# One attention stage of a long fused kernel, rewritten: an unrolled pipeline on 64-row halves, biases moved out of the matmuls, batch norm sums in six parts

### Which function is being tuned?

```python
h = h + _L1_attn_ref(_layernorm(h), W_qk, b_qk, W_v, b_v, gamma, beta)

def _L1_attn_ref(feature, W_qk, b_qk, W_v, b_v, gamma, beta):
    QK = jnp.einsum('bnd,kde->bkne', feature, W_qk) + b_qk[None, :, None, :]
    value = jnp.einsum('bnd,de->bne', feature, W_v) + b_v
    query, key = QK[:, 0], QK[:, 1]
    sm = jax.nn.softmax(key, axis=1)                  # over the tokens
    lam = jnp.einsum('bnd,bne->bde', sm, value)       # 64 x 64 for each sample
    mean = jnp.mean(lam, axis=(0, 2), keepdims=True)
    var = jnp.var(lam, axis=(0, 2), keepdims=True)    # over all samples
    bn = (lam - mean) * jax.lax.rsqrt(var + 1e-5)
    bn = bn * gamma[None, :, None] + beta[None, :, None]
    return jnp.einsum('bnd,bde->bne', query, bn)
```

### What does the change do?

The two hardware loops become straight code, and the first becomes a pipeline in which each engine works on several groups at once: the projection of group i + 1 is issued ahead of the transposes of group i, and the tiles between the engines exist twice. Two samples of 64 features are transposed together into the two 64-row halves of the partitions, and one 128-column weight gives keys in the lower half and queries in the upper. The biases leave the matmuls: VectorE adds that of the keys, ScalarE that of the queries, GpSimd that of the values, onto `lam`. The sum of the exponentials comes out of the product, as a 65th column. Layer norm works on batches of 1, 1, 2, 4, 4 and 4 groups. The batch norm's sums are taken in six parts and then combined, five of the six parts inside the first loop. In the second loop the queries are read where they lie, and the products go to two banks in turn.

```diff
+    BATCHES = ((0, 1), (1, 2), (2, 4), (4, 8), (8, 12), (12, 16))
+    PARTS = ((0, 4), (4, 8), (8, 12), (12, 14), (14, 15), (15, 16))
+    SCALED = ((0, 1), (1, 4), (4, 8), (8, 12), (12, 16))
+    NORM_AT = {0: (3, 3), 1: (3, 2), 2: (4, 2), 3: (4, 1), 4: (4, 1), 5: (4, 1), 6: (5, 2), 7: (5, 1), 8: (5, 1), 9: (5, 1)}
+    ROOT_AT = {-1: 2, 1: 3, 4: 4, 8: 5}
+    PART_AT = {4: (0, 1), 5: (0, 1), 6: (0, 1), 7: (0, 1), 8: (1, 1), 9: (1, 1), 10: (1, 1), 11: (1, 1),
+               12: (2, 2), 13: (2, 2), 14: (3, 4), 15: (4, 4)}
+    NP, MOST = len(PARTS), 16
...
-        misc, QK, VB, EB, LB, OB = psum
-        norm = Norm(ctx, nc, "l1n")
...
+        misc, EB, LB = [ctx.enter_context(nc.psum_tensor(f"l1_ps{k}", [128, 512], F32)) for k in range(3)]
+        KQ, VB = [ctx.enter_context(nc.psum_tensor(f"l1_{name}", [128, 2, 512], F32)) for name in ("kq", "vb")]
+        OB = (misc, EB)
...
+        st, xc, sq = sb("st", [T, 4, MOST]), sb("xc", [T, MOST, E]), sb("sq", [T, MOST, E])
+        xn, xt = sb("xn", [T, S, E]), sb("xt", [128, 2, 2, T])
+        ek, etok, vtok = sb("ek", [E, 2, 2, 2, T]), sb("etok", [T, 2, G, E]), sb("vtok", [T, 2, G, E + 1])
+        top, den = sb("top", [E, 2, 2]), sb("den", [128, G])
+        qall, lam, dev = sb("qall", [128, NG, TG]), sb("lam", [128, S, E]), sb("dev", [128, MOST, E])
...
+            def turn(n):
+                pe.wait_ge(xn_ready, batch_of(n) + 1)
+                if n >= 1:
+                    pe.wait_ge(xt_ready, n)
+                for j in range(2):
+                    mm = pe.transpose(misc[:, T * j:T * j + T],
+                                      xn[:, G * n + 2 * j:G * n + 2 * j + 2, :].rearrange("t s e -> t (s e)"), ident[0:T, 0:T])
+                mm.then_inc(turned, 1)
...
+            def keys_queries(n):
+                pe.wait_ge(xt_ready, n + 1)
+                if n >= 1:
+                    pe.wait_ge(e_in, n)
+                    pe.wait_ge(q_ready, n)
+                for h in range(2):
+                    mm = pe.matmul(KQ[:, h, 0:2 * T], wkq[half(h), :],
+                                   xt[half(h), n % 2].rearrange("p j t -> p (j t)"), start=True, stop=True)
+                mm.then_inc(kq_done, 1)
...
+                    mm = pe.matmul(VB[0:T, s % 2, E * (s // 2):E * (s // 2) + E], xt[half(s), n % 2, s // 2, :], wv[half(s), :], start=True, stop=True)
...
+                    mm = pe.matmul(LB[HI, (E + 1) * s:(E + 1) * s + E + 1], etok[:, n % 2, s, :], vtok[:, n % 2, s, :],
+                                   start=True, stop=True, skip_group_check=True)
...
+            def output(n):
+                pe.wait_ge(scaled, next(p for p, (first, end) in enumerate(SCALED) if first <= n < end) + 1)
+                if n >= 2:
+                    pe.wait_ge(h_done, n - 1)
                 for s in range(G):
-                    mm = pe.matmul(OB[0:T, E * s:E * s + E], qg[:, T * s:T * s + T],
-                                   lam[:, bass.ds(G * n + s, 1), :], start=True, stop=True)
+                    mm = pe.matmul(OB[n % 2][0:T, E * s:E * s + E], qall[HI, n, T * place(s):T * place(s) + T], lam[HI, G * n + s, :],
+                                   start=True, stop=True)
...
+            turn(0)
+            keys_queries(0)
+            values(0)
+            turn(1)
+            for i in range(NG):
+                if live(i + 1):
+                    keys_queries(i + 1)
+                turn_keys(i)
+                if live(i + 2):
+                    turn(i + 2)
+                if live(i + 1):
+                    values(i + 1)
+                contexts(i)
+            pe.wait_ge(q_ready, NG)
+            for n in range(NG):
+                output(n)
...
+            def deviation(b):
+                size_b = G * (BATCHES[b][1] - BATCHES[b][0])
+                act.wait_ge(var_ready, b + 1)
+                act.activation(st[:, 3, 0:size_b], st[:, 2, 0:size_b], ACT.Sqrt).then_inc(std_ready, 1)
...
+                act.activation(qall[HI, n, :].rearrange("p (h t) -> p h t", h=2), KQ[HI, :, 0:2 * T], ACT.Identity, bias=bkq[HI, 0:1]).then_inc(q_ready, 1)
...
+            deviation(0)
+            copy_turned(0)
+            deviation(1)
+            act.wait_ge(consts_in, 16 * len(consts))
+            copy_queries(0)
+            copy_values(0)
+            copy_turned(1)
+            exponential(0)
+            deviation(ROOT_AT[-1])
+            for i in range(NG):
+                if live(i + 1):
+                    copy_queries(i + 1)
+                copy_keys(i)
+                if live(i + 2):
+                    copy_turned(i + 2)
+                if live(i + 1):
+                    copy_values(i + 1)
+                    exponential(i + 1)
+                if i in ROOT_AT:
+                    deviation(ROOT_AT[i])
             act.wait_ge(bvar_ready, 1)
+            act.activation(bn[HI, 3:4], bn[HI, 2:3], ACT.Sqrt).then_inc(bstd_ready, 1)
...
+        @block.gpsimd
+        def _(pool):
+            pool.wait_ge(consts_in, 16 * len(consts))
+            for n in range(NG):
+                now = lam[HI, G * n:G * n + G, :]
+                pool.wait_ge(lam_read, n + 1)
+                pool.tensor_tensor(now, now, bv[HI].unsqueeze(1).to_broadcast([E, G, E]), ALU.add).then_inc(lam_ready, 1)
...
+            def normalise(b):
+                first, end = G * BATCHES[b][0], G * BATCHES[b][1]
+                m = end - first
+                x, c, q = H[:, first:end, :], xc[:, 0:m], sq[:, 0:m]
+                chain(dve.tensor_reduce(st[:, 0, 0:m], x, AX.X, ALU.add))
+                chain(dve.tensor_scalar(st[:, 0, 0:m], st[:, 0, 0:m], 1.0 / E, None, ALU.mult))
+                yield
+                chain(dve.tensor_tensor(c, x, over(st[:, 0, 0:m], E), ALU.subtract))
+                yield
+                chain(dve.tensor_tensor(q, c, c, ALU.mult))
+                yield
+                chain(dve.tensor_reduce(st[:, 1, 0:m], q, AX.X, ALU.add))
+                dve.tensor_scalar(st[:, 2, 0:m], st[:, 1, 0:m], 1.0 / E, EPS, ALU.mult, ALU.add).then_inc(var_ready, 1)
+                yield
+                dve.wait_ge(std_ready, b + 1)
+                chain(dve.reciprocal(st[:, 1, 0:m], st[:, 3, 0:m]))
+                dve.tensor_tensor(xn[:, first:end, 0:E], c, over(st[:, 1, 0:m], E), ALU.mult).then_inc(xn_ready, 1)
+                dve.wait_ge(xn_ready, b + 1)
+                yield
...
+            def below_top(n):
+                keys = KQ[LO, :, 0:2 * T].rearrange("p h (j t) -> p h j t", j=2)
+                dve.wait_ge(kq_done, n + 1)
+                chain(dve.tensor_reduce(top[:], keys, AX.X, ALU.max))
+                chain(dve.tensor_scalar(top[:], top[:], bkq[LO, 0:1], None, ALU.add))
+                dve.scalar_tensor_tensor(ek[:, n % 2], keys, bkq[LO, 0:1], top[:].unsqueeze(3).to_broadcast([E, 2, 2, T]), ALU.add, ALU.subtract
+                                         ).then_inc(e_in, 1)
+
+            def divide(n):
+                dve.wait_ge(lam_done, n + 1)
+                sums = LB[HI, 0:G * (E + 1)].rearrange("p (s e) -> p s e", s=G)
+                chain(dve.reciprocal(den[HI], sums[:, :, E]))
+                dve.tensor_tensor(lam[HI, G * n:G * n + G, :], sums[:, :, 0:E], over(den[HI], E), ALU.mult
+                                  ).then_inc(lam_read, 1)
+                dve.wait_ge(lam_read, n + 1)
+
+            def part_moments(p):
+                first, end = G * PARTS[p][0], G * PARTS[p][1]
+                dve.wait_ge(lam_ready, PARTS[p][1])
+                x = lam[HI, first:end, :].rearrange("p s e -> p (s e)")
+                c = dev[HI, 0:end - first, :].rearrange("p s e -> p (s e)")
+                chain(dve.tensor_reduce(total[HI, p:p + 1], x, AX.X, ALU.add))
+                chain(dve.tensor_scalar(mean[HI, p:p + 1], total[HI, p:p + 1], 1.0 / (E * (end - first)), None, ALU.mult))
+                yield
+                chain(dve.tensor_scalar(c, x, mean[HI, p:p + 1], None, ALU.subtract))
+                yield
+                chain(dve.tensor_tensor(c, c, c, ALU.mult))
+                yield
+                chain(dve.tensor_reduce(spread[HI, 0, p:p + 1], c, AX.X, ALU.add))
+                yield
...
+            running, parts = {}, {}
+            for i in range(NG):
+                if i >= 1:
+                    divide(i - 1)
+                if live(i + 1):
+                    below_top(i + 1)
+                if i in NORM_AT:
+                    b, count = NORM_AT[i]
+                    now = running.setdefault(b, normalise(b))
+                    for _ in range(count):
+                        next(now)
+                if i in PART_AT:
+                    p, count = PART_AT[i]
+                    now = parts.setdefault(p, part_moments(p))
+                    for _ in range(count):
+                        next(now)
+            divide(NG - 1)
+            for _ in part_moments(NP - 1):
+                pass
+
+            each = 1.0 / (S * E)
```

(155 more changed lines are left out.)

### What does the profiler show before the change?

How to read it: one execution, slowest core, us unless ns; L and a number is a source line. 1 busy time by engine, 2 the same in 40 slices (tenths; PEclk the granted TensorE clock), 3 DMA queues, 4 the chain that set the end, 5 groups by cost and what they waited for, 6 DMA issues and landing times. The chain is left out here.

```text
span 9817.6 us, 168484 instructions
## 1 busy us (share of the span) xinstructions
PE 9032.9 (92%) x62410; PEld 5326.6 (54%) x62410; DVE 5117.5 (52%) x13004; ACT 4389.2 (45%) x8749; POOL 1285.6 (13%) x1700
## 2 busy tenths in 40 slices
PE   6999999999999998758788759999999999999998
PEld 4555545555544365434564645666666666666665
DVE  2233222222233365545335977777777777777764
ACT  2222222222223275534443645555555555555554
POOL 1111111111100022401000220111111111111110
PEclk7788999999999999859997879999999999999998
DMA  6677797888856502301000014444444444444442
GB/s 167 166 193 197 193 258 208 231 230 211 229 141 164 143 2 50 64 14 37 16 2 5 3 33 111 112 110 109 108 109 109 109 109 108 108 108 108 109 118 63
DMA packets 783514, 1144.95 MB, mean 117 GB/s; under 512 B 132868, under 2 KB 558456, under 8 KB 758872
## 3 DMA queue, kind: packets, MB, share of 16 engines
q1 hardware_dynamic: 731640, 956.00, 39.2%
q0 software_dynamic: 51072, 178.29, 4.9%
HBM read 783.42 MB, written 199.49 MB: 100 GB/s over the span
## 5 line engine op out<-in xcount | busy, mean ns | idle before, releaser
L2771 PE MATMUL pk_kv<-pk_wt,pk_table 128*128 128x384 f32 x8192 | 2978.7, 485 | 0.0
L3164 DVE SCALAR_TENSOR_TENSOR pk_wt<-pk_sc,pk_ex 128x768 f32<-128x768 f32 x2048 | 1956.3, 956 | 1090.6 <-ACT pk_ex L2937 1076.1
L2937 ACT ACTIVATE pk_ex<-pk_sc,pk_shift 128x768 f32<-128x768 f32 x2048 | 1835.1, 900 | 1097.8 <-PE pk_sc L2759 1097.7
L2771 PEld LDWEIGHTS pk_kv<-pk_wt,pk_table 128*128 128x128 f32 x8192 | 1493.2, 189 | 686.1
L657 ACT ACTIVATE ft_vtmp<-ft_pa,ft_conv_b 128x512 f32<-128x512 f32 x512 | 352.3, 688 | 1928.7 <-PE ft_pa L545 1928.7
L538 PE MATMUL ft_pa<-ft_img,ft_conv_w 96*32 96x504 f32 (+1 forms) x9216 | 1118.3, 621 | 1.5 <-DMA ft_img<-ft_acts_scratch 1.5
L2759 PE MATMUL pk_sc<-pk_stack,pk_sel 96*128 96x384 bf16 x4096 | 1008.1, 327 | 1.4 <-DVE pk_wt L3164 1.3
L769 DVE SCALAR_TENSOR_TENSOR ft_anew<-ft_vtmp 128x512 f32<-128x512 f32 x512 | 354.6, 693 | 864.3 <-ACT ft_vtmp L657 817.7
L2759 PEld LDWEIGHTS pk_sc<-pk_stack,pk_sel 96*128 96x128 bf16 x4096 | 376.2, 99 | 576.5 <-issue 313.2
L538 PEld LDWEIGHTS ft_pa<-ft_img,ft_conv_w 96*32 96x32 f32 x9216 | 269.2, 113 | 618.3 <-issue 546.0
L545 PE MATMUL ft_pa<-ft_inv_w,ft_zt 128*128 128x256 f32 x2048 | 601.7, 419 | 0.0
(11 more groups left out here) (480 smaller groups left out, 12334.5 us busy)
## 6 DMA issues: line engine op xcount, KB each, us to landing
ft_img<-ft_acts_scratch SPq DMA_DIRECT2D x1152, 256.0 KB
pk_table<-in_pk_table_dram SPq DMA_DIRECT2D x128, 2048.0 KB, 9.6
pk_stack<-pk_piece SPq DMA_DIRECT2D x3072, 48.0 KB, 2.2
ft_acts_scratch<-ft_anew POOLq DMA_DIRECT2D x192, 512.0 KB, 7.3
ft_img<-in_x_dram SPq DMA_DIRECT2D x128, 432.0 KB
ft_lines_scratch<-ft_y POOLq DMA_DIRECT2D x200, 256.0 KB, 6.2
ft_y<-ft_lines_scratch SPq DMA_DIRECT2D x400, 128.0 KB, 6.4
f_share<-f_share_scratch SPq DMA_DIRECT2D x32, 768.0 KB, 7.8
```

The source lines that it names most:

```text
L2771: mm = pe.matmul(KV[u][:, 0:TG], table[:, u, 2 * c + k, :], wt[:, g % 3, k, :], start=(c == 0 and k == 0), stop=(c == STEPS - 1 and k == 1))
L2937: act.activation(ex[:, g % 2], SC[g % 2][:, :, 0:TG], ACT.Exp, bias=shift[:]).then_inc(ex_ready, 1)
L3164: dve.scalar_tensor_tensor(wt[:, g % 3], SC[g % 2][:, :, 0:TG], 0.0, ex[:, g % 2], ALU.is_ge, ALU.mult).then_inc(wt_ready, 1)
```

### How fast was the old version?

| | before |
|---|---|
| time, median of 3 executions | 9822.56 us (9800.98 to 9827.01) |
| the profiled execution: its own time, its span | 9819.42 us, 9817.6 us |
| TensorE clock granted, mean of the span | 0.923 |
| TensorE clock granted in slice 18 of 40 of the span (4172 to 4417 us) | 0.5 |
| first transpose of the stage | 4136.27 us |
| last `lam` of the first loop starts | 4295.17 us |
| first product of the second loop | 4315.07 us |

### What happened to the run time?

New time over old: 0.9886, so faster.

The kernel after takes 9693.9 us, the median of 3 executions (9692.07 to 9724.7), against 9822.56 us before: a ratio of 0.9886 with an interval of 0.9856 to 0.9916. Timed once more, with 4 executions against 7 of the kernel before, it took 9705.99 against 9835.96 us, a ratio of 0.9861 (0.9833 to 0.9889).

A forecast was written before the change was run, and what follows sets the result against it. The prediction held the first loop bound by a chain of hand-overs, then by TensorE's work once pipelined. Savings of 71, 13, 14 and 3 us sum to 101: 9822.6 - 101 = 9721.6 us, forecast 9722, range 9695 to 9748 us.

The forecast's parts named there:

- The first loop: First loop of the attention stage: 5.3 to 5.6 us a group, 88 us instead of 159, 71 us less.
- the pace: First loop: TensorE's own work sets it at 5.3 us a group, granted clock 0.5, VectorE close behind.
- TensorE's term: First loop, per group: keys with queries 1.54 us, values 1.54, exponentials' transposes 0.66, product 1.11, input transposes 0.45; 5.3 us.
- Behind the loop: After the first loop: VectorE's sums over `lam`, with one part left, small steps and one root, 6 us; 13 us less.
- The second loop: Second loop: a group falls from 2.42 us, waiting for the query copy, to the products' own 1.53 us; 14 us less.
- The start: Stage start: layer norm ahead of the constants and the missing block of semaphore starts give 3 us.
- Table loads: ScalarE, first loop: two loads a group at 1283 ns each, to shrink to a few around the roots.
- The slower side: First loop: straight code or fixed waits hold groups over 13 us, loop 55 us more, total 9848 us; slower: chance 0.02.

### Why was the prediction right, and where a step of it missed?

The forecast was 9722 us, 101 us less; measured were 129 and 130 us less by the medians, with 9693.9 us a microsecond below the low end of the range given. The second median, 9705.99 us, lies inside the range. The direction held, and the stage that was changed saved 110.2 us where its terms were forecast at 101. The rest of the difference, some 20 us, lies outside the stage, where untouched stages scatter by tens of microseconds; its cause stays open.

**The main cause.** The first loop before was a chain of steps, each waiting for the one before it: one group in 9.92 us with every engine idle in turn, TensorE, the fullest, busy for 71% of the time (106.3 of the 148.8 us from the first `lam` to the last). Now a group takes 4.50 us. With the new instructions put back into the old order, so that no group overlaps the next, it took 7.05 us and the stage 154.3 us. So of the stage's 110.2 us (227.5 to 117.3), 37.0 us are the overlap of groups, and 73.2 us are what came shorter: 43 us (15 groups of 9.92 - 7.05 us) on a shorter chain in each group, the rest around the loop, of it 16.7 us in the second loop. In one turn of each chain, TensorE's products fell from 7.2 to 4.1 us, while VectorE and ScalarE held 2.7 and 2.9 us. So TensorE's own work was most of the chain, and the chain got shorter because that work did. The hardware loops were not the cost: the kernel before with its loops merely written out had 9.99 us a group and a stage of 224.5 us.

**The first loop, forecast 71 us less, measured 77.3.** That overlapping groups would end the chain was right. The step that missed is the pace: TensorE was to set it, at 5.3 us a group, with VectorE close behind at 5.0. In fact VectorE did, 92% busy at 4.50 us a group (4.1 us of its own work), and TensorE was 77% busy. Taking the batch norm's sums out of the loop let it fall to 3.81 us a group with TensorE at 91%. TensorE's term was mis-sized in two lines: values at 1.54 us, measured 0.91, and keys with queries at 1.54 us, measured 1.01. Its five kinds of products came to 4.2 us a group (0.58, 0.91, 1.01, 0.63 and 1.10) and not 5.3. Both lines were priced from products that follow one another; on the two 64-row halves, each with a bank of its own, their records start in pairs, mostly 7 ns apart, where those of values before started one by one every 160 ns. The Trainium skill says as much, in "TensorEngine Tiling (Array Packing)", Key Properties: different tiles can load weights and multiply in parallel. The trace agrees: eight records of values take 0.91 us on two halves, and eight of the second loop, on one half, 1.30 us. That the 71 us came so near is partly luck, as two misses of opposite sign met: each turn was some 1 us shorter than forecast, and the first group, priced like any other at 5.3 to 5.6 us, took 14.1 us to fill the pipeline.

**Behind the loop, forecast 13 us less, measured 13.7.** The size is right and its meaning was not. The forecast had about 1 us of sums a group on VectorE, free since TensorE was to set the pace. But VectorE sets it, and so five of the six parts are for the most part paid for inside the loop. With the sums in one part behind the loop, the loop was 10.4 us shorter, the part behind it 14.0 us longer, and the stage took 120.4 us. The net worth of the six parts is 3.1 us.

**The second loop, forecast 14 us less, measured 16.7.** It was priced at the 1.53 us that one group's products take when they stand alone. Without the wait for a copy they follow one another without a gap, at 1.30 us a group (112 records in 18.15 us).

**The start, forecast 3 us less, measured 2.5,** as the layer norm no longer waits for the constants. The first transpose still does: the first group was normalised by 4172.11 us, and its transpose started at 4174.19 us, when the last constant was there.

**Table loads.** Sixteen loads for the exponential and fifteen for the root became nine in the loops at 1283 ns each, but this was no term of the sum, and rightly: in the chain before, a load lay under a wait for VectorE (one ran from 4189.32 to 4190.60 us, while VectorE still worked on the keys until 4191.54 us). "ScalarE: Activation LUTs" in the Trainium skill, What ACT_TABLE_LOAD costs, gives about 1283 ns for the load itself, and the rows agree. The same section adds about 1380 ns of drain to each switch. Here no drain is seen: in the kernel after a copy ended at 4184.60 us, the load ran from 4184.62 to 4185.90, and the exponential started at 4185.92.

**The slower side** that was named, over 13 us a group from a fixed order, did not come: VectorE found its keys ready.

### What carries over to other kernels?

When even the fullest engine of a loop is busy for only 60 or 70% of it, add up the chain of one turn from the timeline before counting any engine's work: that sum, here 9.9 us and most of it one engine's, is the pace, and both shortening a link and starting the next turn early take from it. Once the turns overlap, count again, as another engine than before may set the pace, and whatever is moved into that engine's idle time has to be priced there. In a long kernel whose other stages scatter by more than the change is worth, read the changed stage from its own first to last instruction.

### What did the runs show of the hardware?

- The granted clock of TensorE stayed at 0.5 (1.2 GHz) through the whole attention stage in every trace, though the engine was 77% busy in the loop after, 91% with the sums taken out, and 96% in the second loop (20.94 of 21.9 us).
- A later stage with the same 944 matmul records takes 224.6 us in one execution and 199.8 us in another of the same kernel, at a granted clock of 0.74 and 0.87. VectorE's busy time is the same to 0.01 us.
- Products on the lower and the upper 64 rows overlapped even where two of one half were issued ahead of two of the other: 0.92 us for the eight records, against 0.91 us alternating, where eight on one half in a steady stream take 1.30 us. Each half had a bank of its own.
- Six sums cost VectorE more than one: 4.42 us for 4096 elements in one instruction, against 3 of 1.22, one of 0.68 and 2 of 0.42 us, 5.2 us together.
